# Six staging buffers for the scaled tokens, a later residual load, and warm-up products behind the token column

### What is the reference?

```python
for _ in range(LOOPS):                      # 2 rounds
    z_norm = _rmsnorm(z, norm_w)
    logits = z_norm @ router_w
    scores = jax.nn.softmax(logits, axis=-1)
    topk_vals, topk_idx = jax.lax.top_k(scores, TOP_K)      # TOP_K = 2
    topk_vals = topk_vals / (jnp.sum(topk_vals, axis=-1, keepdims=True) + EPS)
    cw = jnp.sum(jax.nn.one_hot(topk_idx, E, dtype=z.dtype) * topk_vals[..., None], axis=-2)
    ...
    for e in range(E):
        mixed = mixed + flat_cw[:, e:e + 1] * _swiglu(flat_z, w1[e], w3[e], w2[e])
    z = z + mixed.reshape(B, S, D)
...
h = h + _L0_ffn_ref(_layernorm(h, axis=-1), ...)            # h: the residual
```

### What was edited?

The staging buffers become 6, one for each unit: the first halves and second halves of the two `wide` tiles and two pieces of the `raw` tile. The wait of `normed` for an earlier store goes. The 6 loads of `h` (384 KB each) are issued only when the fourth gathered tile of the first round has been turned over. Of the 8 table products at the end of `slots` 3 stay, and 8 are placed in `loop`, behind the wait for the token column and the weights.

```diff
-        stage = [w[:, 0:TPU * D].rearrange("p (j d) -> p j d", d=D) for w in wide]
...
+        stage = [a.rearrange("p (j d) -> p j d", d=D) for a in [w[:, i * TPU * D:(i + 1) * TPU * D] for w in wide for i in range(2)] +
+                 [cut(i * TPU * D, TPU * D) for i in range(2)]]
+        assert len(stage) == RU
...
                 if r == 0:
                     sp.wait_ge(m.h_stored, 16 * UNITS)
+                    sp.wait_ge(xt_ready, 4 + stood(xt_ready))
                     for w in range(RU):
                         sp.dma_start(spread(m.wide_h[:, w, :]), m.wide_rows(m.h_d)[w]).then_inc(h_loaded, 16)
...
                     spin(XT, 1)
-                spin(XT, 8)
+                spin(XT, 3)
...
                 if r == 0:
                     pe.wait_ge(w_loaded, 16 * 4)
                     pe.wait_ge(w_lo, ONE + LATE_PIECES)
+                spin(XT, 8)
                 for q in range(2):
                     rows_over(q, q, 0)
...
             def normed(r, u):
-                b = u % 2
-                if u >= 2:
-                    act.wait_ge(zn_stored[b], 16 * (u // 2) + since(r)(zn_stored[b]))
                 for j in range(TPU):
-                    last = nc.scalar.activation(stage[b][:, j, :], m.wide_n[:, u, j * D:(j + 1) * D], ACT.Copy, scale=rms[:, u * TPU + j:u * TPU + j + 1])
+                    last = nc.scalar.activation(stage[u][:, j, :], m.wide_n[:, u, j * D:(j + 1) * D], ACT.Copy, scale=rms[:, u * TPU + j:u * TPU + j + 1])
                 last.then_inc(zn_ready, 1)

             def rows_out(r, u):
                 act.wait_ge(zn_ready, u + 1 + since(r)(zn_ready))
-                act.dma_start(zn_rows[u], stage[u % 2]).then_inc(zn_stored[u % 2], 16)
+                act.dma_start(zn_rows[u], stage[u]).then_inc(zn_stored[u % 2], 16)
```

### Where does the old version spend its time?

One profiled execution on the slowest core, in us unless ns is written; L12 is line 12 of the kernel. 1 busy time (PEld: TensorE's weight loads), 2 busy tenths in 40 slices (PEclk: granted clock), 3 DMA queues, 4 the chain that ended last, 5 costly groups with the idle time before them and its releaser, 6 DMA issues. The chain is left out here.

```text
span 1181.9 us, 24583 instructions
## 1 busy us (share of the span) xinstructions
PE 994.4 (84%) x8366; PEld 705.8 (60%) x8367; DVE 711.3 (60%) x1899; ACT 562.8 (48%) x1126; POOL 456.4 (39%) x352
## 2 busy tenths in 40 slices
PE   6979998978878988999887379999996589999990
PEld 5856555544657865887775146666664356666660
DVE  6745569988568686866756434444445744444445
ACT  4549887756464557378635233323323433233320
POOL 5740084652774425332212034434430155344420
PEclk9989999989889998999989579999998689999996
DMA  6403412132101011354558811111114211111116
GB/s 226 138 18 80 133 45 77 43 96 56 51 12 35 10 43 33 124 183 136 214 166 305 315 54 54 58 56 53 58 49 174 85 50 53 58 53 53 58 44 249
DMA packets 87410, 112.32 MB, mean 95 GB/s; under 512 B 48896, under 2 KB 62816, under 8 KB 86304
## 3 DMA queue, kind: packets, MB, share of 16 engines
q1 hardware_dynamic: 71104, 77.40, 20.0%
q0 software_dynamic: 8256, 22.56, 6.1%
q10 hardware_dynamic: 7968, 11.27, 2.8%
HBM read 70.51 MB, written 40.69 MB: 94 GB/s over the span
## 5 line engine op out<-in xcount | busy, mean ns | idle before, releaser
L1368 POOL DMA_INDIRECT y_d<-e_ys,e_target x86 | 84.9, 988 | 223.9 <-DVE e_ys L1744 220.1
L1575 ACT ACTIVATE e_gt_h<-ps 128x512 f16<-128x512 f32 x86 | 51.3, 597 | 226.3 <-PE ps L1471 226.3
L1461 PE MATMUL ps<-experts_hi,e_xt_h 128*128 x344 | 132.1, 384 | 0.7 <-ACT e_xt_h L1566 0.5
L1461 PE MATMUL ps<-experts_hi,e_xt_l 128*128 x344 | 132.0, 384 | 0.0
L1461 PE MATMUL ps<-experts_lo,e_xt_h 128*128 x344 | 131.8, 383 | 0.0
L1732 DVE SCALAR_TENSOR_TENSOR e_raw<-ps,e_raw 128x512 f32<-128x512 f32 x86 | 59.5, 692 | 101.3 <-PE ps L1461 101.3
L1358 POOL DMA_INDIRECT e_raw<-zn_d,e_token x86 | 83.7, 973 | 71.1 <-DMA zn_d<-e_wide 30.6
L1736 DVE TENSOR_TENSOR e_gt_l<-ps,e_gt_h 128x512 f16<-128x512 f32 x86 | 59.5, 692 | 66.4 <-ACT e_gt_h L1575 66.4
L1481 PE MATMUL ps<-experts_hi,e_gt_h 128*128 x344 | 93.8, 273 | 3.1 <-DVE e_gt_l L1736 3.1
L1481 PE MATMUL ps<-experts_hi,e_gt_l 128*128 x344 | 93.8, 273 | 0.0
L1481 PE MATMUL ps<-experts_lo,e_gt_h 128*128 x344 | 93.8, 273 | 0.0
(11 more groups left out here) (262 smaller groups left out, 2866.5 us busy)
## 6 DMA issues: line engine op xcount, KB each, us to landing
t_xin<-x_dram SPq DMA_DIRECT2D x8, 864.0 KB, 4.7
e_wide<-y_d SPq DMA_DIRECT2D x8, 768.0 KB, 5.6
gram_d<-g_gsb SPq DMA_DIRECT2D x128, 40.5 KB
g_gram<-gram_d SPq DMA_DIRECT2D x4, 1296.0 KB, 6.1
g_square<-experts_dram SPq DMA_DIRECT2D x10, 512.0 KB, 6.6
experts_hi<-ehi_d SPq DMA_DIRECT2D x2, 2304.0 KB, 16.0
zn_d<-e_wide ACTq DMA_DIRECT2D x12, 384.0 KB, 2.4
g_w_out<-rest_dram ACTq DMA_DIRECT2D x16, 256.0 KB, 2.8
```

The lines of the kernel that those rows point to most:

```text
L1368: nc.gpsimd.indirect_dma_start(m.y_d, bass.IndirectOffsetOnAxis(ap=target[:, q:q + 1], axis=0), ys[q % 2][:], None).then_inc(scattered[q % ...
L1461: last = nc.tensor.matmul(m.ps[:, 2 * p + c, :], x, w[:, bass.ds(e * (KD * FE) + k * FE, FE)], start=(n == 0), stop=(n == 3 * KD - 1))
L1575: nc.scalar.activation(gt_h[:], m.ps[:, GT, :], ACT.Copy).then_inc(gt_hi, 1)
```

### How fast was the old version?

| | before |
|---|---|
| median of 3 runs | 1182.36 us (1182.18 to 1184.72) |
| the profiled execution | 1183.68 us, its span 1181.9 us, mean granted TensorE clock 0.929 |
| busy share of the span | PE 84%, DVE 60%, ACT 48%, POOL 39% |
| chain that ended last, by line | PE L1461 33.7%, PE L1481 16.1%, DMA `zn_d<-e_wide` 7.5%, PE L1471 6.1% |
| POOL, first gather of round 1, waiting for `zn_d<-e_wide` | 30.6 us, once |
| DMA from 648 to 682 us | 10.60 MB, of which 2.36 MB on the ScalarE queue |
| first 12 products of L1461, round 1 and round 2 | 4.69 and 4.40 us; in the loop 2.59 us |

### Faster or slower?

The edit saved 0.89% of the run time.

| | before | after |
|---|---|---|
| median | 1182.98 us (1182.18 to 1184.72, 4 runs) | 1171.83 us (1171.62 to 1175.27, 4 runs) |
| ratio, 95% interval | | 0.9911 [0.9889, 0.9933] |
| span of the profiled execution | 1181.9 us | 1170.0 us |
| VectorE has the sum of squares, first round (start of `e_ssv`) | 648.03 | 646.47 |
| first gather of the first round issued | 682.06 | 669.90 |

The kernel is 11 us faster. The two spans differ by 11.9 us: 10.6 us lie in the stretch from the sum of squares to the first gather, and 1.56 us arise ahead of it, where the two kernels run the same code. Behind the first gather of the first round the two are alike: 241.29 and 241.48 us to the next sum of squares, then 19.41 us in both to the next gather, and 239.1 and 239.2 us to the end.

What follows compares the result with a forecast made beforehand. The prediction took the token column, at 666.7, as the bound (15.4 us). Its terms, 12 us off the chain, 0.5 us lost and 0.5 us gained, summed to 1170.4 us, range 1166.5 to 1174.5 us.

Steps and rivals of the forecast that it cites:

- main term: End of router to first round's first gather: gather starts near 670 instead of 682.06, so 12 us leave the chain.
- the first round's gather waits for the stores and the second round's for the token column: First gather of each round: scaled-token stores hold the first round's; more buffers free nothing in the second.
- five stores one after another would give 3.5 us: First round's stores: five of 2.4 us each, one after another behind 665.7, would give 3.5 us.
- the bound is the token column: First round's first gather: the token column, at 666.7, bounds the gain at 15.4 us.
- the residual costs 0 to 1 us inside the loop: In the loop: residual load meets gathers four tiles ahead and scatters with one turn of slack; loss 0 to 1 us.
- the table products, placed behind the token column, give back 0.5 us: Before the first real products: a lifted clock there, mostly hidden by VectorE's gate work, gives 0.5 us in all.
- The rival of the forecast: Stores starve beside weights, land near 681; residual holds back first scatters by several us: 1186 us; chance of slower 0.02.

### Why was the prediction right?

The prediction was 1170.4 us, with 1166.5 to 1174.5 as its range; the kernel took 1171.83 us against 1182.98 before, a ratio of 0.9911 [0.9889, 0.9933]. The direction, the place of the gain and nearly its size were right. Its main term was too large, and the small gain that it gave the table products did not show in the time.

**The main cause.** Before the first expert product all six scaled units, 2.36 MB in rows of 1 KB, must be in device memory. Three things slow these stores, and the change removes two. While the last expert weights move in SyncE's queue, the stores creep: 66 packets against 66, but 0.07 MB against 1.62 MB in 4 us. Once the weights have landed, the stores could run at 1.49 MB in 4 us. In the kernel before they ran at half of that or less, for two reasons: with two buffers one store waited for another's landing (with this brake alone, 0.78 MB in 4 us), and the residual load ran beside them (with this brake alone it took every second packet and left them 0.76 MB). With both brakes it was worse: from 665 to 669 us of the kernel before the residual moved 1.42 MB and the stores 0.03 MB. Six buffers without the later residual load shortened the stretch from the sum of squares to the first gather from 34.03 to 29.18 us; the later residual load without the buffers, to 29.45 us; both together, to 23.43 us. The two gains add up to 9.4 of the 10.6 us; the 1.2 us on top are hardly more than the 0.8 us between two kernels whose stores are alike. With both parts and the table products where they were before, it was 22.67 us.

**That the first round's gather waits for the stores and the second round's for the token column: right.** In the second round the stretch from the sum of squares to the gather is 19.41 us before and after.

**That 12 us leave the chain: 10.6 us did.** The forecast put the last landing near 669 and the gather near 670, counted in the trace of the kernel before. Measured in the trace after, the gather is at 669.90, but the sum of squares of that run is 1.56 us early; with these added it is at 671.46. The forecast divided all bytes by 0.41 MB per us and had the engines full until 668. That came out: the changed kernel moved 8.05 MB in the 20 us up to 666.44, which is 668.0 with the 1.56 us added, at 0.40 MB per us (the rows of 1 KB alone move at 0.37). The mis-sized step is what follows, from the end of the full stretch to the last landing: the forecast had 1 us, and it took 2.6. What moved from 665 to 669 us of the changed kernel, in 40 slices of 0.1 us:

```profile
GB/s 399 348 400 389 369 420 379 358 410 379 338 338 215 72 61 113 21 20 31 20 31 20 20 31 20 20 31 20 20 31 20 20 31 20 20 31 10 0 0 0
```

From 667 to 668 us the DMA engines' share was 0.07, one engine of sixteen. Each DMA ends with 16 landing signals: of those of the last store 15 had come by 666.98 and one came at 669.01; of those of the last weights 15 had come by 661.10 and one at 663.31. So the weights ended 2.2 us late on one engine, and the stores behind them, some 6 us of work on each engine, 2.0 us late. That both were the same engine fits these numbers, but the trace does not name it, and why it was behind stays open. In the kernel before the last of the 16 signals of the last weights came 0.7 us behind the fifteenth.

That the span fell by 11.9 us all the same is due to the 1.56 us ahead of the change, where the code is the same; that part of the hit is luck.

**That five stores one after another would give 3.5 us: too little.** With the residual loaded later and two buffers kept, the stretch was 4.58 us shorter: the sixth store was issued 1.3 us behind the fifth and not behind its landing, and the first landed 16.6 us behind the sum of squares, 17.7 in the kernel before.

**That the bound is the token column: right, and not reached.** Token column and gather were 5.6 us apart after the change. When the last weights were held back until the stores had landed, the gather did follow the column, 18.77 us behind the sum of squares, but its rows took 7.2 us to land and the products waited for the weights; the kernel took 1174.14 us.

**That the residual costs 0 to 1 us inside the loop: right, at the low end.** It was loaded from 687 to about 697 us, and from the first gather to the next sum of squares the kernel took 241.48 us, 241.29 before, in which the first twelve expert products took 4.95 us, and 4.69 before.

**That the table products, placed behind the token column, give back 0.5 us: wrong.** From the first gather to the first expert product the first round took 5.87 us, 6.23 before, but the first twelve expert products lost 0.26 us again. The placed products ran at once when the column was there, at 664.37 to 667.33, and TensorE then stood for 5.6 us until the first gathered rows came; the granted clock was back at 0.50 and the first twelve products took 4.95 us. In the second round they ended 1.8 us ahead of the rows, and the twelve took 4.46 us, 4.40 before. With the products put back the kernel took 1170.48 us, with a ratio of 0.9883 [0.9866, 0.9900] that overlaps. In the one run in which they ended as the work began, with the last weights held back until the stores had landed, the twelve products took 2.59 us, but the 8 table products themselves cost 3.4 us.

**The rival of the forecast**, stores that get no bandwidth beside the weights and land near 681 (1186 us), had the mechanism half right: they get next to none while the weights move, but all but 0.05 MB of these are there at about 661, 20 us earlier than the rival needs. Nor did the residual hold the loop back, as said above.

The Trainium skill, page "DMA: Bandwidth & Descriptors", section "Queues, rings and completion order", says that each DMA engine goes round the queues that have work and switches only at packet boundaries. Where both queues were seen to move, the rows agree: 66 against 66 packets with long pieces, 570 against 572 with 2 KB pieces, 768 against 765 with 1 KB rows, and 0.07, 0.55 and 0.76 MB for the stores. The section takes a packet as some 9 to 17 descriptors; what the profile counts as a packet here is a single row or piece, and with long pieces these alternate one for one even within 1 us (16 against 16), so by the measurement the turns are that short. The stretch in which the second store of the kernel before stood still for 2.7 us does not follow from taking turns. The same page, section "Issuing engines are not separate DMA queues", bears on why another issuing engine bought the stores no lane of their own; here the two queues together moved at most 1.84 MB in any window of 4 us that was read.

### What carries over to other kernels?

When small rows must be written while large weights are loaded, look at packets and bytes of each queue in the stretch, not at the order of issue: where both queues moved here they alternated by packet, so 1 KB rows beside 24 KB pieces nearly stood still (0.07 MB in 4 us), and beside 1 KB rows they got half. Loads that nobody reads soon belong behind the transfer on the chain, and a transfer that is split over buffers needs all of its parts waiting at once; here the steps alone gave 0.35% and 0.31%, and both gave 0.9%. Read such steps in the stretch between two events, where they were 4.85, 4.58 and 10.6 us and nearly add up; the medians, with intervals of 0.2% to either side, cannot tell that. A transfer that is split over 16 engines ends with the slowest of them: compare its last landing signal with the other fifteen (2.0 us apart for the last store here).

### What was not expected of the hardware?

**An issue can hold the engine that issues.** With the weights in the way and three stores waiting, ScalarE's fourth store took 3.36 us to issue and its fifth 2.74 us, against 0.37 us alone; its scaling of the sixth unit stood for 2.24 us meanwhile. With little in the way the same issues took 0.37 to 0.78 us, in the run with the last weights behind the scaling; that the queue was full is a reading, and no row shows its length. No cost is to be seen here: from 661 to 666 us the DMA engines moved stores without a gap.

**The same code ahead of the change moved by 9 us.** The sum of squares came at 644.66 us in one profiled run and at 653.51 in another. In part this goes with the granted TensorE clock, which drops in different places (0.96 on the mean from 600 to 640 us in the first of these runs, 0.87 in the second). Windows from 610 us of the kernel before, with the clock as the third number from the end:

```profile
610.00:615.00 5.00, 3.12 (x21) 2.41 (x20) 2.73 (x6) 4.12 (x10) 0.00 (x0) 0.87 0.94 286
615.00:620.00 5.00, 5.00 (x39) 4.91 (x38) 0.00 (x0) 0.00 (x0) 0.00 (x0) 0.79 0.35 123
```

The same windows of the changed kernel:

```profile
610.00:615.00 5.00, 3.12 (x27) 2.46 (x26) 2.75 (x6) 4.13 (x10) 0.00 (x0) 1.00 0.96 283
615.00:620.00 5.00, 5.00 (x49) 5.00 (x47) 0.00 (x0) 0.00 (x0) 0.00 (x0) 1.00 0.36 127
```

Both stood level at 606 us (an inverse root on GpSimd began at 606.35 and 606.36), and the last store of `h` was issued at 629.25 and 627.6: the 1.56 us between the two profiles arise in between, where this dip lies. From 615 to 620 us TensorE was busy throughout in both. What sets it off stays open. A gain of 0.2% is therefore read from a stretch between two events of one trace, and not from one pair of runs.
